# A mixture-of-experts transformer layer: experts' results read one pack later, row numbers read by GpSimd itself, the first layer's biases inside its weights

## The diff under test

In the experts' stage VectorE reads the results of pack k-1 in step k, where it read those of pack k; GpSimd reads the row number straight from the pack's last column, and does so for the next pack ahead of the scatter of this one; ScalarE's load of a buffer waits for that conversion on GpSimd. The copy `number` and its semaphore go. In the first layer the normalised features sum to zero, so the last row of the weights is subtracted from all rows, the last feature becomes 1 (`imT`, its row 127 set once), and the freed row holds the biases; VectorE's addition of `ropeb` goes, and v is copied by ScalarE between two exponentials. Declarations are left out here.

```diff
@@ -149,6 +147,10 @@
         soon_f, now_f, wait_f = (record[:, t::4] for t in range(3))
+        lastqk = cut(0, 0, 8 * H).rearrange("p (g c) -> p g c", g=8)
+        lastv = cut(0, 8 * H, H)
+        biasqk = cut(0, 9 * H, 8 * H)[H - 32:H, :].rearrange("p (g c) -> p g c", g=8)
+        biasv = cut(0, 17 * H, H)[H - 32:H, :]
         sums = two("sums", [128, BLOCKS, 32])
@@ -311,8 +311,9 @@
         consts = [
-            (trif[:, :], tri), (ropet[:, :, :], rope), (bqk0[:, :], b_qk0),
-            (wqk0[:, :, :], w_qk0), (wv0[:, :], w_v0), (bv0[:, :], b_v0.broadcast_to([HALF, H])), (wo0[:, :, :], w_o0),
+            (trif[:, :], tri), (ropet[:, :, :], rope),
+            (wqk0[:, :, :], w_qk0), (biasqk, b_qk0), (lastqk, w_qk0[H - 1:H].broadcast_to([H, 8, H])),
+            (wv0[:, :], w_v0), (biasv, b_v0), (lastv, w_v0[H - 1:H].broadcast_to([H, H])), (wo0[:, :, :], w_o0),
             (wqk1[:, :, :], w_qk1), (onerow[:, :], one_row), (wv1[:, :], w_v1),
@@ -549,7 +550,7 @@
             pe.wait_ge(memset_done, 1)
-            pe.wait_ge(tables_step, 6)
+            pe.wait_ge(tables_step, 3)
             pe.wait_ge(consts_in, 16 * len(consts))
@@ -578,9 +579,9 @@
                     pe.matmul(bank(p, g // 2, 128, (g % 2) * N, (g % 2 + 1) * N), (wqk0 if a == 0 else wqk1)[:, g, :],
-                              xhT[p][:, :], start=True, stop=True)
+                              (imT if a == 0 else xhT)[p][:, :], start=True, stop=True)
                 for t in range(2):
-                    ins = pe.matmul(bank(p, t, HALF, 2 * N, 2 * N + H), xhT[p][:, t * HALF:(t + 1) * HALF],
+                    ins = pe.matmul(bank(p, t, HALF, 2 * N, 2 * N + H), (imT if a == 0 else xhT)[p][:, t * HALF:(t + 1) * HALF],
                                     (wv0 if a == 0 else wv1)[:, :], start=True, stop=True)
@@ -590,7 +591,7 @@
                     ins = pe.matmul(bank(p, g // 2, 128, (g % 2) * N, (g % 2 + 1) * N), wqk0[:, g, :],
-                                    xhT[p][:, :], start=True, stop=True)
+                                    imT[p][:, :], start=True, stop=True)
                 ins.then_inc(qkv_ps[p], 1)
@@ -820,7 +821,7 @@
                 if a == 0:
-                    act.activation(xhT[p][:, :], bank(p, 0, 128, 0, N), ACT.Identity).then_inc(xT_ready[p], 1)
+                    act.activation(imT[p][0:H - 1, :], bank(p, 0, H - 1, 0, N), ACT.Identity).then_inc(xT_ready[p], 1)
                 else:
@@ -833,6 +834,11 @@
                                ACT.Identity).then_inc(lg_ready[p], 1)
+
+            def copy_values(p, done):
+                act.activation(va[p][:, :, :, 0:HD],
+                               ps[0:HALF, 4 * p:4 * p + 2, 2 * N:2 * N + H].rearrange("p t (h d) -> p t h d", d=HD),
+                               ACT.Identity).then_inc(done[p], 1)
@@ -848,6 +854,10 @@
                     exponentials(hp, ha, hn, 0, 1)
+                if la == 0 and more:
+                    act.wait_ge(rope_step[lp], lnum * 2 + 1)
+                    copy_values(lp, v_ready0)
+                if heavy:
                     exponentials(hp, ha, hn, 1, 0)
@@ -860,9 +870,7 @@
                                    ).then_inc(qk_copied[lp], 1)
-                    act.activation(va[lp][:, :, :, 0:HD],
-                                   ps[0:HALF, 4 * lp:4 * lp + 2, 2 * N:2 * N + H].rearrange("p t (h d) -> p t h d", d=HD),
-                                   ACT.Identity).then_inc(v_ready1[lp], 1)
+                    copy_values(lp, v_ready1)
                 if heavy and la == 0:
@@ -915,7 +923,7 @@
                 if not (isinstance(m, int) and m == BLOCKS_MAX // RING - 1):
-                    act.wait_ge(number_done, m * 4 + p + 1)
+                    act.wait_ge(number_used, m * 4 + p + 1)
                     load_rows(p, look[1])
@@ -923,7 +931,7 @@
             for p in range(RING):
-                act.wait_ge(ey_out[p], 16 * (BLOCKS_MAX // RING) + 16)
+                act.wait_ge(ey_out[p], 16 * (BLOCKS_MAX // RING) + (32 if p == RING - 1 else 16))
             y = choice_y.rearrange("(t q k) c -> q t k c", q=HALF, k=2)
@@ -939,7 +947,7 @@
-            for n, s in enumerate([tok_out, *ey_out]):
+            for n, s in enumerate([tok_out, *ey_out, ey_out[RING - 1]]):
                 pool.dma_start(scratch[n:n + 1, :], iota[0:1, :]).then_inc(s, 16)
@@ -1034,7 +1042,7 @@
                     if more:
-                        pool.wait_ge(rope_step[lp], lnum * 3 + 3)
+                        pool.wait_ge(rope_step[lp], lnum * 2 + 2)
                         pool.tensor_tensor(qk[lp][:, :, :], rt[lp][:, 0:4, :], rt[lp][:, 4:8, :], ALU.add
@@ -1058,36 +1066,45 @@
             settled(pool)
+            def row_numbers(m, p):
+                pool.wait_ge(rows_in[p], m * 16 + 16)
+                pool.wait_ge(ey_out[p], m * 16 + (32 if p == RING - 1 else 16))
+                settled(pool)
+                pool.tensor_scalar(eu[p][:, :], ex[p][:, H:ROW], BIG, None, ALU.add).then_inc(number_used, 1)
+
             def write_rows(m, p):
-                pool.wait_ge(number_done, m * RING + (p + 1))
-                pool.wait_ge(ey_out[p], m * 16 + 16)
-                settled(pool)
-                pool.tensor_scalar(eu[p][:, :], number[p][:, :], BIG, None, ALU.add).then_inc(number_used, 1)
-                pool.wait_ge(number_used, m * RING + (p + RING + 1))
+                pool.wait_ge(number_used, m * RING + (p + 1))
                 pool.wait_ge(ey_ready, m * RING + (p + 3))
...
-            pool.sem_inc(number_used, RING)
-            with pool.Fori(0, BLOCKS_MAX // RING) as it:
+            last = BLOCKS_MAX // RING - 1
+            row_numbers(0, 0)
+            with pool.Fori(0, last) as m:
                 for p in range(RING):
-                    write_rows(it, p)
+                    row_numbers(m + (p + 1) // RING, (p + 1) % RING)
+                    write_rows(m, p)
+            for p in range(RING):
+                if p < RING - 1:
+                    row_numbers(last, p + 1)
+                write_rows(last, p)
...
                 dve.sem_inc(s, 1)
-            for s in (eT_ready, ey_ready):
-                dve.sem_inc(s, 2)
+            dve.sem_inc(eT_ready, 2)
+            dve.sem_inc(ey_ready, 1)
             dve.sem_inc(fin_ready, BUFS)
...
             for p in range(2):
+                dve.memset(imT[p][:, :], 1.0)
                 dve.memset(bank(p, 0, 128, 2 * N, 32 * BLOCKS), 1.0)
@@ -1146,12 +1163,11 @@
-            for g in range(4):
-                dve.tensor_scalar(ropeb[:, g, :], ropet[:, g, :], bqk0[:, g:g + 1], None, ALU.mult)
-                dve.tensor_scalar(rt[0][:, g, :], ropet[:, 4 + g, :], bqk0[:, 4 + g:5 + g], onerow[:, 0:1] if g >= 2 else 0.0,
-                                  ALU.mult, ALU.add).then_inc(tables_step, 1)
-            dve.wait_ge(tables_step, 5)
-            dve.tensor_tensor(ropeb[:, :, :], ropeb[:, :, :], rt[0][:, 0:4, :], ALU.add).then_inc(tables_step, 1)
+            dve.tensor_tensor(wqk0[:, :, :], wqk0[:, :, :], lastqk, ALU.subtract)
+            dve.tensor_tensor(wv0[:, :], wv0[:, :], lastv, ALU.subtract).then_inc(tables_step, 1)
+            dve.wait_ge(tables_step, 2)
+            dve.tensor_tensor(wqk0[H - 32:H, :, :], wqk0[H - 32:H, :, :], biasqk, ALU.add)
+            dve.tensor_tensor(wv0[H - 32:H, :], wv0[H - 32:H, :], biasv, ALU.add).then_inc(tables_step, 1)
             dve.wait_ge(iota_done, 1)
@@ -1288,15 +1304,8 @@
                                       ).then_inc(rope_step[p], 1)
-                    if m == 0:
-                        dve.wait_ge(rope_step[p], n * 3 + 1)
-                        dve.tensor_tensor(rt[p][:, 0:4, :], rt[p][:, 0:4, :], ropeb[:, :, :], ALU.add).then_inc(rope_step[p], 1)
-                dve.wait_ge(rope_step[p], n * 3 + 3)
+                dve.wait_ge(rope_step[p], n * 2 + 2)
                 dve.tensor_tensor(qkb[p][:, :, :], rt[p][:, 0:4, :], rt[p][:, 4:8, :], ALU.add).then_inc(qkb_ready[p], 1)
-                dve.tensor_tensor(va[p][:, :, :, 0:HD],
-                                  ps[0:HALF, 4 * p:4 * p + 2, 2 * N:2 * N + H].rearrange("p t (h d) -> p t h d", d=HD),
-                                  bv0[:, :].rearrange("p (h d) -> p h d", d=HD)[:, None, :, :].broadcast_to([HALF, 2, NH, HD]),
-                                  ALU.add).then_inc(v_ready0[p], 1)
@@ -1397,7 +1406,7 @@
                 dve.tensor_copy(at(now_u, 4), turn_of)
-                dve.tensor_copy(at(now_f, 4), turn_of)
+                dve.tensor_copy(now_f[:, RING + 1:], turn_of[:, 0:BLOCKS_MAX - 1])
                 dve.tensor_copy(at(soon_f, 2), turn_of).then_inc(table_step, 1)
@@ -1416,13 +1425,12 @@
                 dve.tensor_copy(eT[p % 2][:, :], ps[:, p % 2, 0:128]).then_inc(eT_ready, 1)
-                dve.wait_ge(number_used, m * RING + (p + 1))
-                dve.tensor_copy(number[p][:, :], ex[p][:, H:ROW]).then_inc(number_done, 1)
-
-            def results(m, p, look):
```

(26 more changed lines are left out.)

## The program it belongs to

```python
h = tok(x)                                        # patches, five products, layer norm
h = concatenate([h, txt], axis=1)                 # (64, 164, 128)
# first layer: 8 heads of 16
qkv = layernorm(h) @ Wqkv.T + bqkv
q, k = rope(q), rope(k)
h = h + softmax(q @ k.T / 4) @ v @ Wproj.T + bproj
# second layer
x = layernorm(h); x1 = layernorm(x, ln1_g, ln1_b)
x = x + attention(x1 @ wq, x1 @ wk, x1 @ wv) @ wo # no biases, no rope
x2 = layernorm(x, ln2_g, ln2_b)
gate_v, gate_i = top_k(softmax(x2 @ wr), 2)       # capacity of each expert: 656 rows
buf[expert, slot] = x2 of the tokens that chose it
y = gelu(buf @ w1 + b1) @ w2 + b2                 # per expert, 128 -> 512 -> 128
h = h + x + sum over k of y[chosen slot] * gate_v
```

## Baseline

| | before |
|---|---|
| time, median of 3 | 2703.82 us |
| profiled execution: its own time, its span | 2705.22 us, 2703.5 us |
| granted TensorE clock, mean share of full | 0.936 |
| TensorE busy (products) | 2265.0 us, 84% |
| VectorE busy | 1832.6 us, 68% |
| GpSimd busy | 1488.6 us, 55% |
| ScalarE busy | 1057.7 us, 39% |
| 0 to 190 us (tokens): DMA share | 0.84 |
| 190 to 2030 us (attention): TensorE busy | 1670.4 us |
| 2030 to 2572 us (experts): TensorE, GpSimd busy | 475.7 us, 309.0 us |
| 2572 to 2704 us (sum): DMA share | 0.48 |

### Its profile

The page is one execution under the profiler, slowest core; times in us unless marked ns, Lnnn a source line. Parts: engine busy times, 40 slices in busy tenths (PEclk is TensorE's granted clock), DMA queues, the critical chain, the costliest instruction groups (busy, mean ns, idle before and its releaser), DMA issues.

```text
span 2703.5 us, 65694 instructions
## 1 busy us (share of the span) xinstructions
PE 2265.0 (84%) x19725; PEld 1838.5 (68%) x19726; DVE 1832.6 (68%) x5210; ACT 1057.7 (39%) x2481; POOL 1488.6 (55%) x1834
## 2 busy tenths in 40 slices
PE   4639899999989999898999998999895999899950
PEld 3427676777676777676777676777774888888850
DVE  3446777777777777777777777777774555555558
ACT  0013444434444444444434444444442544455430
POOL 0223656656666666656656666566665555555540
PEclk9758999999999999999999999999996999999985
DMA  7880000000000000000000000000003565411127
GB/s 182 193 172 9 15 15 20 12 11 12 12 14 17 13 12 11 11 11 14 10 9 9 10 11 12 11 9 9 10 9 97 173 200 151 133 37 30 30 58 196
DMA packets 182119, 133.01 MB, mean 49 GB/s; under 512 B 43037, under 2 KB 161386, under 8 KB 182089
## 3 DMA queue, kind: packets, MB, share of 16 engines
q10 hardware_dynamic: 89760, 62.00, 9.8%
q1 hardware_dynamic: 55752, 58.56, 7.2%
q0 software_dynamic: 36576, 12.07, 2.4%
HBM read 78.98 MB, written 68.51 MB: 55 GB/s over the span
## 4 chain that ended last, share of the span: by engine, by line
PE 43%; DVE 18%; issue 17%; POOL 9%; ACT 6%; DMA 2%; SPq 2%; POOLq 1%; ACTq 1%; DVEq 1%
PE ps L572 10%; PE ps L631 6%; PE ps L580 6%; PE ps L645 4%; POOL choice_y L1069 4%; PE ps L638 4%; DVE wide L1287 4%; PE ps L612 3%; PE ps L583 2%; DVE mx L1189 2%; PE ps L621 2%; DVE qkb L1295 2%; POOL eu L1065 2%; ACT big L817 2%; ACT qkb L858 2%
## 5 line engine op out<-in xcount | busy, mean ns | idle before, releaser
L817 ACT ACTIVATE big<-ps 82x656 f32<-82x656 f32 x512 | 364.5, 712 | 846.6 <-PE ps L572 846.6
L572 PE MATMUL ps<-qm,wide 128*82 128x164 f32 x4096 | 648.2, 310 | 28.5 <-DVE qm L1342 27.1
L572 PEld LDWEIGHTS ps<-qm,wide 128*82 128x82 f32 x4096 | 574.1, 155 | 84.7 <-issue 50.6
L1189 DVE TENSOR_REDUCE mx<-ps 82x4 f32<-82x656 f32 x512 | 413.1, 835 | 129.6 <-PE ps L612 120.8
L1018 POOL DMA_INDIRECT slots_x<-x,scu x256 | 366.7, 1432 | 157.1 <-issue 156.8
L1069 POOL DMA_INDIRECT choice_y<-big,eu x228 | 249.6, 1095 | 222.4 <-DVE big L1425 193.7
L913 ACT ACTIVATE big<-ps,b1c 128x128 f32<-128x128 f32 x912 | 261.0, 368 | 263.1 <-PE ps L769 260.3
L1038 POOL TENSOR_TENSOR qk<-wide 128x656 f32<-128x656 f32 x64 | 143.8, 2246 | 307.2 <-DVE wide L1287 307.2
L769 PE MATMUL ps<-big,wide 128*128 128x128 f32 x1824 | 263.1, 287 | 37.3 <-DVE big L1418 34.3
L769 PEld LDWEIGHTS ps<-big,wide 128*128 128x128 f32 x1824 | 222.2, 192 | 74.9 <-issue 42.2
L638 PE MATMUL ps<-zeros,ident 128*128 128x512 bf16 x703 | 253.4, 423 | 0.0
(11 more groups left out here) (177 smaller groups left out, 3441.3 us busy)
## 6 DMA issues: line engine op xcount, KB each, us to landing
wide<-in_w SPq DMA_DIRECT2D x128, 256.0 KB
slots_x<-zeros ACTq DMA_DIRECT2D x4, 5289.0 KB, 56.4
big<-slots_x ACTq DMA_DIRECT2D x228, 64.5 KB
choice_y<-zeros ACTq DMA_DIRECT2D x32, 328.0 KB
store<-in_x SPq DMA_DIRECT2D x64, 108.0 KB
big<-choice_y ACTq DMA_DIRECT2D x16, 320.0 KB
wide<-choice_y ACTq DMA_DIRECT2D x16, 320.0 KB
slots_x<-x,scu POOLq DMA_INDIRECT x256, 4.1
```

What stands on the lines that cost most here:

```text
L572: ins = pe.matmul(bank(p, j, HALF, g * N, (g + 1) * N), keys[p][:, j, g, s * HALF:(s + 1) * HALF], qm[p][:, g, :], start=True, stop=True)
L817: act.activation(pT[p][:, s, 4 * half:4 * half + 4, :].rearrange("p (b g) n -> p b (g n)", b=2), R[p][0:HALF, 2 * half:2 * half + 2, 0:2 * ...
L1189: dve.tensor_reduce(mx[p][:, s, :].rearrange("p (g j r) -> p j g r", g=2, j=4)[:, b:b + 2, :, HD], R[p][0:HALF, b:b + 2, 0:2 * N].rearrang ...
```

## A guess before measuring

GpSimd was taken to bound the experts' stage, then TensorE at 2.2 to 2.25 us a pack. From 2703.8 us, minus 30 (experts), minus 13 (attention), plus 3 (prologue) gave 2664 us, range 2634 to 2692 us.

## Timing with the edit

The kernel now needs 2.4% less time.

| | before | after |
|---|---|---|
| time, median | 2704.44 us (2703.39 to 2707.86, 4 runs) | 2640.84 us (2637.69 to 2643.97, 4 runs) |
| ratio | | 0.9763, 95% interval 0.9746 to 0.9780 |
| profiled execution: its own time, its span | 2705.22 us, 2703.5 us | 2643.97 us, 2642.2 us |
| granted TensorE clock, mean | 0.936 | 0.945 |

What follows compares the result with a forecast made beforehand.

Steps and rivals of the forecast that it cites:

- the experts' 30 us: Experts' stage: the forecast saving, taken as 0.13 us times 228 packs.
- GpSimd sets the pace of the experts' stage: Experts' stage: GpSimd's 2.38 us per pack, 228 times, is 543 us, the whole stage; TensorE needs less.
- It shortens the cycle by 0.1 to 0.2 us of 2.38: GpSimd, experts' stage: converting the next pack's numbers ahead overlaps the scatter's waits, saving 0.1 to 0.2 us a pack.
- TensorE then holds the period at 2.2 to 2.25 us: Experts' stage: TensorE becomes the limit, its first products being 2.13 us apart in a run without a stall.
- The strongest way to slower: Experts' stage: row loads wait for GpSimd's conversion, delaying GELU and TensorE 0.1 us a pack, 23 us: 2717 us; slower 0.07.
- VectorE no longer waits for TensorE with the next pack's copies behind it: Experts' stage: VectorE reads results a pack later, so it no longer stands waiting for TensorE; no separate size.
- In attention only 0.1 us by the addition and about as much by the values on ScalarE: Attention's first layer: dropped addition and ScalarE's value copy gain 0.2 us together times 64 halves, 13 us.
- the rest of VectorE's saving buys nothing: Attention's first layer: the rest of the 1.25 us that VectorE saves brings no time.
- The prologue's larger loads cost 3 us: Prologue: 0.59 MB more of broadcast weight rows at 182 to 193 GB/s costs 3 us.

## Review

### Why the prediction was right, and where it was not

The forecast was 2664 us (2634 to 2692), faster with a chance of 0.86; measured were 2640.84 us. Direction and range held, the range in part by luck: attention brought 42.6 us where 13 were forecast, and the experts' 30 us came out near the measured 24.4 by two misses that cancel. The main cause of the measured 64 us is the first layer's part, 37 us with that part alone (ratio 0.9862). Its cause is VectorE's addition of the rotated biases, 0.84 us in each first-layer half, that fell away: it makes each pair of images 0.75 us shorter, 24 us in all, and some 20 us of fewer clock drops come with it, less a start 4.8 us later. The experts' part brings the other 27 us as the rest of two large opposite effects.

- *GpSimd sets the pace of the experts' stage, and converting the next pack's numbers ahead of the scatter shortens its cycle.* Right, and shown: with everything else equal and the row loads kept clear of GpSimd, the conversion ahead alone took the kernel from 2666.06 to 2606.75 us. The gap from conversion to scatter fell from 0.95 to about 0.5 us: the 0.76 us from GpSimd's MOVE for a scatter to the scatter no longer have to follow that pack's own conversion.
- *It shortens the cycle by 0.1 to 0.2 us of 2.38.* Too little: the gap lost 0.45 us, and in the same pair of kernels the mean spacing of the scatters fell from 2.31 to 2.04 us, where TensorE held it.
- *TensorE then holds the period at 2.2 to 2.25 us, since its packs are 2.13 us apart without a stall.* Wrong step, though the period came out at 2.22 us. In the stretch that was read as free of stalls VectorE waited in both packs for GpSimd's conversion (0.30 and 0.38 us), so GpSimd had a hand in that spacing; TensorE's own is 1.89 us. Before, none of the 227 spacings was under 1.95 us, with the change 101 were, and with the number copy kept as well 170. The sum of 30 us was near the measured 24.4 us (537.5 to 513.1 us) because the next point was also missed, the other way.
- *The strongest way to slower: ScalarE's row loads wait for GpSimd's own conversion, 23 us if GpSimd's cycle stays as it was.* The wait is real and was taken for a rival, not for a term: 170 of 224 loads went out within 0.2 us of the conversion's end. With VectorE's copy of the numbers kept, so that the loads don't wait for GpSimd, the kernel took 2606.75 us, by the ratios to before (0.9634 against 0.9763) 35 us less than the change; keeping the copy only adds work on VectorE, so what pays is the wait that it takes away. Without the conversion ahead the same wait would have made the change slower than before: 2837.36 us, by a ring of conversion, row load (2.7 to 3.3 us), transposition, result and scatter.
- *VectorE no longer waits for TensorE with the next pack's copies behind it.* It had no number of its own in the sum, and none was measured apart. With the results read in their own step the kernel took 2651.23 us against 2640.84, 0.16% by the ratios, within the intervals; 3 us of stage. But there ScalarE's loads no longer waited for GpSimd (2 of 224 within 0.2 us of a conversion's end), while VectorE waited for TensorE again and no two packs were less than 1.99 us apart. So reading later lets TensorE come to its 1.89 us and also, where GpSimd reads the numbers, brings in the loads' wait. What it is worth with the number copy kept and the conversion ahead, no run shows.
- *In attention only 0.1 us by the addition and about as much by the values on ScalarE, 64 times, 13 us; the rest of VectorE's saving buys nothing.* This is the term that was mis-sized: attention became 42.6 us shorter. A pair of images gained 0.75 us, 24 us in all. The start of the max products (from which the maxima are taken) was compared with the modelled end of the product ahead of them, which left 0.1 us; after, they came 0.17 us sooner, in the half that was read 0.07 us ahead of that modelled end. The wait inside the eight of them, put at about 0.1 us, was 0.30. The values' move was credited too: with v copied by VectorE again the kernel took 2643.83 us (ratio 0.9753, against 0.9763), so the addition's going alone accounts for it.
- *Not in the sum at all:* TensorE's clock. Before, 16 stretches between pairs of images were longer through drops to 1.2 GHz, 34 us in all; in the seven kernels with the new first layer there were 6 to 8, 14 to 18 us. These 16 to 20 us go with the shorter schedule in every trace; why it has fewer drops no run here settles.
- *The prologue's larger loads cost 3 us.* Attention started 4.8 us later; in the six other kernels that have these loads it started 1.7 to 9.4 us later than before, one execution each: the sign holds, the size stays open.

### What to carry to other kernels

On an engine that converts an index and then scatters by it, issue the next item's conversion ahead of this item's scatter: here the order alone was worth 59 us. Before a small copy on another engine is removed as overhead, ask whom it decouples: the 0.15 us number copy kept the row loads clear of GpSimd's order, and its removal, with the results read a pack later, cost 35 us. A spacing read from the trace before is only a floor if nothing paces that engine there; follow the chain back in the same stretch first.

### What the runs showed of the hardware

Drops of TensorE's clock from 2.4 to 1.2 GHz came in a regular row in the kernel before, one in every second pair of images (about 116 us), each worth 2.05 us, behind the same busy time of TensorE (0.94 of 2 us) that had no drop in the pair ahead. In the seven kernels with a pair 1.3% shorter 6 to 8 stretches between pairs were longer in place of 16.

VectorE's copy of an expert's weights (0.63 us, SBUF to SBUF) held up a scatter on GpSimd when it was already running as the scatter started. After, that was so for 162 of the 228 scatters: they took 1.20 us in the median and 1.38 at most, and ended 0.91 to 0.97 us behind the end of the copy, however long it still ran. The 57 scatters in which the copy began later took 1.06 us at most. Before, the copy began behind the scatter's start in 205 of 228, and these took 1.06 us in the median; only 9 started into a running copy, and took up to 1.50 us. The Trainium skill's page "SBUF — State Buffer", section "SBUF: two separate sides", says that a DMA issued by GpSimd waits for its descriptors while VectorE copies in a mode that takes both ports. The trace after agrees, with 0.14 us a scatter in the median; which mode the copy ran in, the trace doesn't say.
